# Running sums of the expert masks on VectorE instead of products on TensorE

**Profiler page.** How to read it: one execution, slowest core, us unless ns; L and a number is a source line. 1 busy time by engine, 2 the same in 40 slices (tenths; PEclk the granted TensorE clock), 3 DMA queues, 4 the chain that set the end, 5 groups by cost and what they waited for, 6 DMA issues and landing times. The chain is left out here.

```text
span 1198.3 us, 16894 instructions
## 1 busy us (share of the span) xinstructions
PE 913.0 (76%) x5172; PEld 585.6 (49%) x5172; DVE 871.1 (73%) x2535; ACT 567.8 (47%) x1243; POOL 519.7 (43%) x532
## 2 busy tenths in 40 slices
PE   7899975898888895000007989999988899999887
PEld 6766744666666674000004433333322467688565
DVE  6457897599999773666435888788887569777465
ACT  3322277566666573000004367777767543434553
POOL 3100058777777765777764431111112144453000
PEclk9989985899999996555557999999999999999899
DMA  4060161676767766333332622222211300110001
GB/s 161 1 279 19 38 159 32 180 211 212 211 211 211 213 212 190 102 98 97 102 95 87 217 76 72 72 73 72 73 19 27 118 27 28 53 53 1 1 27 45
DMA packets 74523, 124.97 MB, mean 104 GB/s; under 512 B 12283, under 2 KB 52289, under 8 KB 73025
## 3 DMA queue, kind: packets, MB, share of 16 engines
q1 hardware_dynamic: 58944, 81.80, 22.1%
q0 software_dynamic: 15360, 41.96, 12.7%
q10 hardware_dynamic: 128, 0.13, 0.1%
HBM read 83.80 MB, written 35.66 MB: 100 GB/s over the span
## 5 line engine op out<-in xcount | busy, mean ns | idle before, releaser
L2026 DVE CUSTOM_DVE_ANT_0 masked<-ps,causal 128x128 f32<-128x128 f32 (+7 forms) x256 | 181.1, 754 | 40.7 <-PE ps L1825 39.7
L1539 POOL DMA_INDIRECT h_t<-modulated_rows,ga_rows x192 | 182.2, 949 | 60.8 <-issue 56.4
L145 PE MATMUL ps<-consts,xn 128*128 128x128 f32 x128 | 19.6, 303 | 170.3 <-PEq L78 104.3
L1551 POOL DMA_INDIRECT big<-expert_rows,slot x128 | 126.1, 985 | 53.1 <-issue 40.5
L2006 ACT ACTIVATE xn<-ps 128x512 f32<-128x512 f32 (+3 forms) x256 | 111.7, 512 | 44.2 <-PE ps L1847 43.2
L1458 DVE SCALAR_TENSOR_TENSOR xn<-big,weights,xn 128x256 f32<-128x256 f32 x128 | 62.5, 488 | 84.1 <-DMA big<-expert_rows,slot 80.1
L151 ACT ACTIVATE h_t<-ps,modc 128x512 f32<-128x512 f32 x24 | 17.4, 777 | 188.0 <-PE ps L145 97.6
L1130 PE MATMUL ps<-h_t,xn 128*128 128x128 f32 x768 | 104.4, 280 | 0.0
L145 PEld LDWEIGHTS ps<-consts,xn 128*128 128x128 f32 x128 | 16.5, 158 | 175.6 <-issue 110.0
L1130 PEld LDWEIGHTS ps<-h_t,xn 128*128 128x128 f32 x768 | 96.0, 196 | 0.6 <-issue 0.6
L1847 PE MATMUL ps<-qk 99*128 99x512 bf16 (+3 forms) x288 | 86.4, 332 | 5.4 <-ACT xn L2006 3.1
(11 more groups left out here) (321 smaller groups left out, 2197.8 us busy)
## 6 DMA issues: line engine op xcount, KB each, us to landing
expert_rows<-h_t SPq DMA_DIRECT2D x96, 256.0 KB
qk<-qk_parts SPq DMA_DIRECT2D x72, 128.0 KB, 2.7
big<-in_gu SPq DMA_DIRECT2D x8, 1024.0 KB, 11.0
qk_parts<-parts SPq DMA_DIRECT2D x16, 384.0 KB, 2.6
raw<-in_mlp SPq DMA_DIRECT2D x16, 384.0 KB, 3.1
room<-in_down SPq DMA_DIRECT2D x4, 1024.0 KB, 10.7
h_t<-modulated_rows,ga_rows POOLq DMA_INDIRECT x192
h_t<-qk_parts SPq DMA_DIRECT2D x24, 128.0 KB, 2.7
```

Of the source, the lines that this page charges most:

```text
L1539: nc.gpsimd.indirect_dma_start(xg[:, u % 4, i, :], None, row_dram, bass.IndirectOffsetOnAxis(ap=idxg[:, 2 * u + i:2 * u + i + 1].bitcast(U ...
L1551: nc.gpsimd.indirect_dma_start(yg[:, t % 2, k, :], None, y_dram, bass.IndirectOffsetOnAxis(ap=slots[:, n:n + 1].bitcast(U32), axis=0))\
L2026: nc.vector.tensor_tensor_reduce(masked[:, at % 2, 0:k], ps[:, bank:bank + (k + GW - 1) // GW, :] .rearrange("p a n -> p (a n)")[:, 0:k], ...
```

**Starting point.**

| what | value |
|---|---|
| median of 3 runs | 1199.39 us (1198.3 to 1199.54) |
| the profiled execution's own time | 1200.1 us |
| its span in the trace | 1198.3 us |
| mean granted TensorE clock | 0.893 of full speed |
| TensorE (PE) busy | 913.0 us, 76% |
| VectorE (DVE) busy | 871.1 us, 73% |
| ScalarE (ACT) busy | 567.8 us, 47% |
| GpSimd (POOL) busy | 519.7 us, 43% |

**Reference program.**

```python
x = h.reshape(Bb * Tt, Hh)                    # 2048 x 256
logits = x @ gate_w.T                         # 2048 x 64
topv, topi = jax.lax.top_k(logits, TOP_K)     # TOP_K = 8
rw = jax.nn.softmax(topv, axis=-1)
W = jnp.zeros((N, E)).at[jnp.arange(N)[:, None], topi].set(rw)
gu = jnp.einsum('nh,eih->nei', x, gu_w)
gate, up = (gu[..., :I], gu[..., I:])
inter_w = jax.nn.silu(gate) * up * W[:, :, None]
out = jnp.einsum('nei,ehi->nh', inter_w, dp_w)
sh_inter = jax.nn.silu(x @ sh_gate_w.T) * (x @ sh_up_w.T)
out = out + jax.nn.sigmoid(x @ sh_gate1_w.T) * (sh_inter @ sh_down_w.T)
```

**Patch.** VectorE adds up the masks tile by tile. `earlier16[:, t]` holds the sum of the masks of all tiles ahead of tile t, in 16 bits, and `earlier16[:, NT]` the sum of all 16. It is made in 16 additions of 128x64, each waiting for the one before, four behind each group's choice (the first two fours both stand between the choices of groups 1 and 2). TensorE then has one product for the counts, and for the ranks of a half three: the triangle with the masks, ones with the sums, and the experts' first rows. It starts these when the sums, and the count taken from them, are there. The new tile lies in a free part of the buffer `big`, whose last load now waits for the ranks too.

```diff
+            sums_at = sh_at + KC * P
+            earlier16 = big[:, sums_at:sums_at + (NT + 1) * E0 // 2].bitcast(F16).rearrange("p (t e) -> p t e", e=E0)
+            s_cum = sem("c_chosen_before")
...
                     sp.wait_ge(s_shgu, NG)
+                    sp.wait_ge(s_rank, BATCH)
                     sp.dma_start(big[:, TAIL:], a["gu0"][:, TAIL:]).then_inc(s_tail, 16)
...
+                    def ranks(n):
+
+                        out = ps[:, n, :].rearrange("p (t e) -> p t e", t=TB)
+                        ts = slice(n * TB, (n + 1) * TB)
+                        nc.tensor.matmul(out, tri16[:, :], m16[:, ts, :], start=True, stop=False)
+                        nc.tensor.matmul(out, ones16[:, :], earlier16[:, ts, :], start=False, stop=False)
+                        nc.tensor.matmul(out, q16[:, :], bc(later16[:, :], 1, TB), start=False,
+                                         stop=True).then_inc(s_rank, 1)
...
                     pe.wait_ge(s_cst, 2)
-                    pe.wait_ge(s_m, 2)
-                    within(0, True)
-                    before(0)
-                    for t in range(TB):
-                        nc.tensor.matmul(bank(1), ones16[:, :], tiles_of(t, TB), start=t == 0, stop=False)
-                    pe.wait_ge(s_m, NG)
-                    for t in range(NT):
-                        last = nc.tensor.matmul(ps[0:E0, 5, 0:1], m16[:, t, :], ones16[:, 0:1], start=t == 0,
-                                                stop=t == NT - 1)
-                    last.then_inc(s_cnt, 1)
-                    within(1, False)
-                    before(1)
+                    pe.wait_ge(s_cum, NG)
+                    nc.tensor.matmul(ps[0:E0, 5, 0:1], earlier16[:, NT, :], ones16[:, 0:1], start=True,
+                                     stop=True).then_inc(s_cnt, 1)
                     pe.wait_ge(s_q, 1)
                     for n in range(BATCH):
-                        nc.tensor.matmul(bank(n), q16[:, :], bc(later16[:, :], 1, TB), start=False,
-                                         stop=True).then_inc(s_rank, 1)
+                        ranks(n)
...
+                    def summed(g):
+
+                        step = b_link(dve)
+                        if g == 0:
+                            step(nc.vector.memset(earlier16[:, 0, :], 0.0))
+                        dve.wait_ge(s_m, g + 1)
+                        for t in range(4 * g, 4 * g + 4):
+                            last = nc.vector.tensor_tensor(earlier16[:, t + 1, :], earlier16[:, t, :], m16[:, t, :],
+                                                           ALU.add)
+                            if t < 4 * g + 3:
+                                step(last)
+                        last.then_inc(s_cum, 1)
+                        dve.wait_ge(s_cum, g + 1)
+
...
                     choose(1)
+                    summed(0)
+                    summed(1)
                     choose(2)
+                    summed(2)
                     choose(3)
+                    summed(3)
```

**Forecast.** The prediction took VectorE's choices, then counts, ranks, shared products, ScalarE and GpSimd as the path. Its terms, 2.2 + 0.95 + 2.4 = 5.6 us, less a little for cheaper additions, gave 1204.8 us, range 1202.0 to 1207.0.

**Outcome.** Run time went up by 0.69%.

The changed kernel takes 1208.3 us, median of 10 runs (1204.2 to 1210.58), against 1199.46 us for the kernel before in the same runs: a ratio of 1.0069, with a 95% interval of 1.0056 to 1.0082, so 8.8 us slower by the medians. The forecast was 1204.8 us with a range up to 1207.0 us. The profiled execution took 1207.5 us, with a span of 1205.7 us.

A forecast was written before the change was run, and what follows sets the result against it.

The forecast's parts named there:

- The additions put the ranks off by 2.2 us: Ahead of the ranks: VectorE's additions and memset, at 0.22 us per addition, partly hidden or won back, start ranks 2.2 us later.
- Four more rank products on the path cost 0.95 us: At the ranks: six products instead of two, at 0.24 us each, add 0.95 us before the shared products.
- TensorE falls to half clock in its pause: TensorE, almost idle from 156.2 to about 163 us, falls to 1.2 GHz, so the ranks begin at half clock.
- That costs 2.4 us: In ranks and shared products: half of the 4.9 us that half clock lasted after 213.04 is lost, 2.4 us.
- A delay of the shared products goes through one-hots, list and gathers to the end, so the routing stretch is the whole sum: Behind the shared products: GpSimd's one-hots, list and gathers run as a chain, so their delay, in all 5.6 us, reaches the end.

**Why the prediction named the right stretch and came out too low.**

The main cause of the 8.8 us is what the change takes away from TensorE. The additions alone, put into the old kernel, cost 2.5 us (1199.33 to 1201.8 us). Two things follow from the rest, and each was undone by an experiment. TensorE stands still for 5.97 us ahead of the counts and does the ranks and the shared products at half clock: with products put in that keep it at work there, the time fell from 1208.3 to 1205.68 us. And with 35 products fewer, a load of 16 KB of instructions falls on a store in layer 1 that other work waits for: with 35 idle products of one column added, the time fell from 1208.28 to 1205.26 us. With both cures at once (20 products in the pause and 15 idle ones) the same change took 1202.8 us, 5.5 us less. What remains over the kernel before, 2.9 us by the medians and 3.6 us by the ratio, are VectorE's additions and four more rank products in the place where all wait for them. How much of the half clock is owed to the removed products and how much to the additions wasn't separated: with the additions alone TensorE fell to half clock too in the profiled execution, after a pause of only 2.07 us.

The prediction went by these steps:

- *The additions put the ranks off by 2.2 us.* Right. Eight additions took 1.77 us, 0.22 us each with their wait, as estimated. The ranks began 2.2 us later. (With the additions alone in the old kernel the time rose from 1199.33 to 1201.8 us, but this doesn't confirm the step by itself: TensorE fell to half clock there too, and part of the delay was given back later.)
- *Four more rank products on the path cost 0.95 us.* A little low: at full clock, ranks and shared products took 7.25 us and not 6.07, so 1.2 us. Each third rank product started about 0.3 us after the one before it, not 0.24.
- *TensorE falls to half clock in its pause.* Right: the granted clock was 0.76 over 158 to 160 us and 0.50 over 160 to 168 us, where it was 1.00 before. The Trainium skill, "TensorE: Matmul & The Clock Gate", Part 1, says that the default state is throttled and activity releases it; the trace agrees with it by those numbers.
- *That costs 2.4 us.* Somewhat low in the traces: 3.2 us. It was taken from one return of the clock in the trace of before, 4.9 us after TensorE had become dense. Here it took 6.9 us (162.36 to 169.2). With the same products at full clock the stretch took 7.25 us and not 10.41. In a second trace of the changed kernel the clock came back after 5.9 us and the stretch took 9.92 us, so 2.7 us. In the times TensorE kept at work is worth 2.5 to 2.6 us.
- *A delay of the shared products goes through one-hots, list and gathers to the end, so the routing stretch is the whole sum.* This step failed, and in both directions: the sum put the later stages at nothing. Of the 6.3 us at the token list 5.1 us were left when layer 1 began. Then 2.5 us were added in layer 1, which no term of the sum had: TensorE waited 2.55 us for its first q and k loads. With 35 idle one-column products on TensorE, which move the load of 16 KB of instructions away from the stores of q and k, that wait was 0.6 us and the time 1205.26 us; without them the kernel took 1208.28 us on the same chip. These 3.0 us are most of the 3.5 us by which the forecast was too low: 1204.8 us is near the kernel without that wait. The size is loose, as the 95% intervals of the two ratios overlap (1.0035 to 1.0069 with the idle products, 1.0047 to 1.0103 without).

The terms as measured are 2.2 + 1.2 + 3.2 + 2.5 = 9.1 us, less about 1.2 us given back in the expert units, so 7.9 us. The two profiled executions differ by 8.0 us (7.4 us of span and 0.63 us of early lead), the medians by 8.8 us.

That the instruction load causes the wait is shown as far as this: adding TensorE instructions alone moved it and shrank the wait. In the three traces with the load among the stores of q and k parts, the last of these took 4.5, 4.5 and 4.8 us to land and the first load of q and k came 4.2 to 4.5 us after it; in the five traces with the load elsewhere, the stores of this stretch took 2.5 to 2.6 us and the first load came after 2.3 us. That the load and the store meet on one DMA engine is inferred from this and wasn't tried by itself. The Trainium skill, "Runtime: NRT & Kernel Launch", Instruction fetch mechanics, says that a sequencer fetches blocks of 16 KiB through its own DMA queue and that the cost is mostly hidden. The trace agrees with the size, but in this case the cost wasn't hidden: it was paid by a transfer that others waited for.

How much of a half-clock delay is paid at the end stays open in part. In the profiled execution with the additions alone TensorE also fell to half clock, its shared products ended 5.2 us late, and the execution was only 2.9 us longer; while 6.53 us of delay put in at the token list came out as 6.7 us. In the medians, keeping TensorE at work gained 2.5 us with the old number of instructions (1205.26 to 1202.8 us) and 2.6 us with fewer (1208.3 to 1205.68 us), where the traces show 2.7 to 3.2 us at the shared products.

**What to carry to other kernels.**

Work of TensorE that hides behind another engine may still hold up its clock: before it is taken away, add up the pause that it leaves, and price what follows at half clock until the clock is back, with a range from more than one return in the trace. Count what is added at the point where all wait, not what is removed in all: 40 products went and 5 came, and the path got longer. And a kernel with another number of instructions has its instruction loads elsewhere; when a difference shows up in a stage that the change doesn't touch, look for the queue of instructions there, and bring the number back with idle instructions as a test.

**What the runs showed of the hardware that was not expected.**

- TensorE's clock came back 4.9 us after dense work began in one place and 6.9 us after in another, with a like load. It fell 3.3 us after the last product in the kernel before and 3.5 us after it in the changed kernel, and in the kernel with the additions alone it was at half from 162 us on although work had begun again at 160.5 us after a pause of only 2.07 us. The Trainium skill, "TensorE: Matmul & The Clock Gate", Part 1, says that the point of change varies from run to run of one kernel; two traces of the changed kernel agree: the clock came back 6.9 us after the first rank product in one and 5.9 us in the other.
- A VectorE operation of 128x128 integers took 1.17 us while GpSimd multiplied two tiles, and 0.23 us while GpSimd stood still. First the kernel before, then the changed one, both in the view of the tile that it writes:

```profile
L1374 DVE TENSOR_SCALAR slot_part<-slot x1: 1172/1172/1172, 164.9 to 164.9; 128x128 int32<-128x128 int32 x1
```

```profile
L1376 DVE TENSOR_SCALAR slot_part<-slot x1: 227/227/227, 168.6 to 168.6; 128x128 int32<-128x128 int32 x1
```

  The Trainium skill, "SBUF — State Buffer", Who interferes with whom, says that VectorE in some modes and GpSimd share a pair of ports under an exclusive lock, and that the later one is blocked until the first is done; the two durations agree with it. The slow operation ended at 166.11 us, within 0.1 us of the end of GpSimd's multiply (166.03 us). It gave VectorE about 1.9 us back here, which were worth nothing, as GpSimd and ScalarE waited for the shared products.
- One load of 16 KB of instructions, 2.6% of 16 DMA engines over 4 us, went with a store that landed in 4.5 us and not 2.6, and with a wait of 2.55 us on TensorE, in a stage about 490 us behind the change.
